# Two expert groups instead of three in layer 1, and a new written-out order of the background work, in a two-layer perceiver kernel

## The chip, the cores and the metric

The kernel runs on one core of a Trainium2 chip. The metric is the device time of one execution in microseconds (us), as the median of several runs. A core has five engines that run their own instruction queues in order and wait for one another by semaphores: TensorE (PE in the profile, with its weight loads as PEld), VectorE (DVE), ScalarE (ACT), GpSimd (POOL) and SyncE (SP, which here only issues DMAs).

## The reference

The input is `x` (4 batches of 128 tokens, 128 wide), a context of 2048 tokens for each batch, and a mask. Two layers run one after the other; each adds three blocks to `x`, always after a normalisation:

```
x = x + L0_xattn(layernorm(x), ctx)      # 16 heads of 8, 2048 keys
x = x + L0_attn(layernorm(x))            # self-attention, 128 tokens, banded mask, rope
x = x + L0_ffn(layernorm(x))             # router, 8 experts of 512 + 1 shared, gelu, top 2
x = x + L1_xattn(layernorm(x), ctx, mask)
x = x + L1_attn(layernorm(x))            # 16 query heads, one key/value head, causal, rope
x = x + L1_ffn(layernorm(x))             # router, 8 experts of 176 + 2 shared, silu gate, top 2
```

The mixture of experts is computed densely: every expert for every token, weighed by the gate (zero for experts not chosen). The layer-1 expert is

```
eo = einsum(silu(x @ wg[e]) * (x @ wu[e]), wd[e]);  y = sum over e of gate[e] * eo + shared
```

All of it is float32 at the reference's accuracy; attention scores are made from bfloat16 parts that add up to it.

## The kernel before

**One list sets every order.** `PLAN` is a flat list of items such as `("score", n, half, kt, bank)` or `("up1", g, i, k)`. Each engine's program walks the same list and issues its own part of each item, so the list fixes the order on every queue at once. What an item waits for is written in the item's code (semaphores); PSUM tiles are claimed in list order from two rings: `tiles` (three tiles of 512 columns: pT0, pT1, pX) and `scores` (two of 1024 columns: pS0, pS1). An item that claims a tile waits until the one that had this tile before has been emptied.

**Numbering.** `n` is 0 to 3 for the batches' cross-attention in layer 0 and 4 to 7 in layer 1. Self-attention runs in "turns": turn 0 is batches 0 and 1 of layer 0 together, turn 1 is batch 2, turn 2 is batch 3; turns 3, 4 and 5 are the same for layer 1. `FG` gives the groups of batches for the experts: layer 0 has (0, 1) and (2, 3), layer 1 has (0, 1), (2) and (3).

**Stages.** The list is `opening0() + units(0) + middle() + units(1) + ending()`.

- The opening loads, projects keys and values of batch 0 and makes the first row maxima.
- `units(layer)` are eight units, two for each batch (half of the heads each), of 16 steps. A step makes a block of scores (`score`, TensorE, line 698; in layer 1 the mask is added by a product at line 694), its exponential (ScalarE, line 1005), row maxima for the next unit (`max`: TensorE line 656, VectorE line 1290 or, with the mask, 1292) and weighs the values (`pv`, line 709). `background(layer)` puts other items into these steps at (unit, step): the next batch's keys (`key`, `split`, done by VectorE or GpSimd) and values (`val`), the end of the batch before (`take`, `xturn`, `xback`, `xout`: copy out, transpose and normalise, transpose back, output projection and addition to `x`), masks (`mask`, `mload`), and the self-attention of the first three batches.
- Self-attention of a turn: `stats`, `apply`, `turn` (normalisation and a transpose, line 600), `aq`, `ak`, `av` (projections), `swapq`, `swapk` (rope), `stq`, `stk` (stacked bfloat16 parts, eight of each or one; the copies are on ScalarE or on VectorE, line 1216), and for each batch `amax` (row maxima, four of them, line 1338), `aneg`, `ashift` (line 664), `attend`, `apv`, `aturn`, `aback`, `aout` (addition at line 1373).
- Experts: for a group `stats`, `apply`, `turn` of its norm `("f", layer, g)`, then `route` (router logits on TensorE, some 23 small operations on VectorE, lines 1388 to 1429), in layer 0 `gt` (transposed gates, line 815). Layer 0: `up0` (gelu at line 1090) and `down0` (line 841). Layer 1: `up1` makes the gate's and the up projection's tile (line 858, one from each ring), ScalarE the silu (1101), VectorE the product (1466, `hidden1`), for two halves of 88 rows; `down1` is line 869, and VectorE weighs its result into `acc` (1441, `weigh`, one operation for each batch). `fin` adds it to `x` (1452, 1454).
- `middle()` mixes the self-attention of batches 2 and 3 and the experts of layer 0 (group 0, then group 1 beside the first row maxima of layer 1). `mix(a, b)` spreads two lists over one another evenly; `CUTS` says how many expert items go to each part.
- `ending()` mixes expert group 0 of layer 1 with the self-attention of batches 2 and 3. Batch 2's self-attention is followed by its own `stats`, `apply`, `turn` and `route` for group 1. Then comes group 1, mixed with the normalisation and router of group 2, and last group 2. Each group's rows are sent out by SyncE.

The lines at which the groups are set and used in the ending:

```
FG = (HALVES, (range(2), range(2, 3), range(3, 4)))
    two += [(("stats", ("f", 1, 1)), ("apply", ("f", 1, 1)), ("turn", ("f", 1, 1))), (("route", 1, 1),)]
    out += mix(second, experts[18:])
    return flat(out) + experts1(2) + [("fin", 1, 2)]
```

## Time and profile before

| | us |
|---|---|
| median of 3 runs (lowest, highest) | 858.55 (856.87, 861.51) |
| the profiled execution's own time | 859.04 |
| its span | 857.2 |
| TensorE busy | 771.9 (90%) |
| TensorE weight loads busy | 492.5 (57%) |
| VectorE busy | 603.5 (70%) |
| ScalarE busy | 464.5 (54%) |
| GpSimd busy | 105.9 (12%) |

The chain that ended last is to 70% TensorE and to 17% VectorE. The mean granted TensorE clock is 0.962 of full speed. DMA moves 45 MB at a mean of 53 GB/s. How to read it: times in a timeline are from the start of the span; a row gives start, duration, engine, source line, operation, output and inputs, the count, and in brackets how long the engine had been idle before it and what ended that. A clock of 1.00 is 2.4 GHz, 0.50 is 1.2 GHz. A share of busy time is a mean over very different stages, which is why the rows below are cut by stage.

### The profile page before, as it was taken

Reading aid. Unit: us, or ns where it says so; the run is one execution under the profiler, and the core shown is the slowest. Engines: PE = TensorE matmul, PEld = TensorE weight load, DVE = VectorE, ACT = ScalarE, POOL = GpSimd, SP = SyncE. Lnnn points to the kernel's source line nnn. Section 1 sums busy time; section 2 is a strip of 40 time slices with the busy share of each in tenths; the row PEclk is TensorE's granted clock in tenths of the full one; section 3 lists DMA queues with packets and bytes.
Section 4 is the critical chain, followed back from the end, with each engine's and each line's share of the span. In section 5 each row is a group of like instructions: output and inputs, shape, how many; then the busy total and the mean of one; then the engine's idle time right before and its main releaser. Section 6 shows DMA issues by size and latency. Waiting matters only on the chain.

```text
span 857.2 us, 20815 instructions
## 1 busy us (share of the span) xinstructions
PE 771.9 (90%) x8299; PEld 492.5 (57%) x8299; DVE 603.5 (70%) x1536; ACT 464.5 (54%) x663; POOL 105.9 (12%) x117
## 2 busy tenths in 40 slices
PE   7989999998998978775989999999999999887777
PEld 3235656654656754553765566566556666554566
DVE  7888889788787454435678977877887774454654
ACT  4336676674656846554434656556546556443332
POOL 2611020030100006015003001200200000000000
PEclk9989999999999999997998999999999999985999
DMA  7723505315160000630006300450360400000000
GB/s 261 128 58 60 91 2 93 58 29 100 23 232 2 2 11 4 100 88 26 1 15 102 83 2 1 111 89 2 67 101 9 128 2 2 2 1 1 7 0 8
DMA packets 17234, 45.08 MB, mean 53 GB/s; under 512 B 6939, under 2 KB 7963, under 8 KB 16283
## 3 DMA queue, kind: packets, MB, share of 16 engines
q1 hardware_dynamic: 15123, 35.59, 20.9%
q0 software_dynamic: 1152, 4.19, 1.8%
q10 hardware_dynamic: 864, 3.96, 1.2%
q8 instruction: 67, 1.10, 0.5%
q14 instruction: 28, 0.23, 0.1%
HBM read 18.30 MB, written 0.26 MB: 22 GB/s over the span
## 4 chain that ended last, share of the span: by engine, by line
PE 70%; DVE 17%; issue 6%; ACT 5%; POOL 1%; SPq 0%; DVEq 0%; DMA 0%; ACTq 0%; POOLq 0%
PE pO L709 13%; PE pS L698 11%; PE pT L656 7%; PE pS L694 6%; PE pX L656 4%; DVE mx L1290 3%; PE pS L825 3%; PE pT L617 3%; PE pT L841 2%; PE pT L644 2%; PE pT L672 2%; DVE ctx_sb L1466 2%; DVE qst L1312 2%; PE pX L841 2%; DVE pT L1292 1%
## 5 line engine op out<-in xcount | busy, mean ns | idle before, releaser
L1005 ACT ACTIVATE p_sb<-pS 128x1024 f32<-128x1024 f32 x136 | 138.3, 1024 | 115.6 <-PE pS L698 109.8
L698 PE MATMUL pS<-qst,big 128*128 128x256 bf16 x1024 | 194.2, 274 | 0.0
L698 PEld LDWEIGHTS pS<-qst,big 128*128 128x128 bf16 x1024 | 96.1, 98 | 88.9 <-issue 21.8
L656 PE MATMUL pT<-big,qst 96*128 96x512 bf16 x341 | 132.2, 388 | 7.7 <-DVE mx L1290 2.7
L1292 DVE CUSTOM_DVE_ANT_0 pT<-pT,mbf 128x512 f32<-128x512 f32 x167 | 114.9, 706 | 31.4 <-PE pT L656 30.0
L1290 DVE TENSOR_REDUCE mx<-pT 128x1 f32<-128x512 f32 x174 | 114.4, 684 | 17.1 <-PE pT L656 15.1
L694 PE MATMUL pS<-identb,mbf 128*128 128x512 bf16 x256 | 98.7, 385 | 0.0
L1005 ACT ACTIVATE ctx_sb<-pS 128x1024 f32<-128x1024 f32 x64 | 65.4, 1024 | 45.5 <-PE pS L698 45.4
L1005 ACT ACTIVATE mbf<-pS 128x1024 f32<-128x1024 f32 x64 | 64.2, 1024 | 28.5 <-PE pS L698 28.4
L1292 DVE CUSTOM_DVE_ANT_0 pX<-pX,mbf 128x512 f32<-128x512 f32 x89 | 62.8, 705 | 14.9 <-PE pX L656 14.6
L656 PE MATMUL pX<-big,qst 96*128 96x512 bf16 x171 | 66.3, 388 | 2.7 <-DVE mx L1292 1.2
L709 PE MATMUL pO<-p_sb,v_sb 128*9 128x128 f32 x2048 | 67.9, 273 | 0.0
L1290 DVE TENSOR_REDUCE mx<-pX 128x1 f32<-128x512 f32 x82 | 56.1, 684 | 8.2 <-PE pX L656 7.6
L709 PEld LDWEIGHTS pO<-p_sb,v_sb 128*9 128x9 f32 x2048 | 49.5, 90 | 18.1 <-issue 17.0
L656 PEld LDWEIGHTS pT<-big,qst 96*128 96x128 bf16 x341 | 33.1, 97 | 28.2 <-issue 6.1
L1101 ACT ACTIVATE ctx_sb<-pS 88x128 f32<-88x128 f32 (+1 forms) x60 | 18.2, 308 | 56.2 <-PE pS L858 52.2
L825 PE MATMUL pS<-xnt,big 128*128 128x256 f32 x144 | 44.6, 409 | 3.5 <-ACT p_sb L1005 1.6
L1567 POOL TENSOR_TENSOR kf<-kf,kp 128x512 f32<-128x512 f32 x14 | 16.2, 1154 | 244.6 <-ACT kf L978 244.3
L1558 POOL TENSOR_TENSOR rstd<-ve,mhalf 128x2 f32<-128x2 f32 (+2 forms) x14 | 9.3, 664 | 220.5 <-DVE ve L1167 220.5
L1292 DVE DVE_READ_ACCUMULATOR2_ANT mx<- 128x1 f32 x256 | 35.7, 139 | 0.1
L709 PE MATMUL pO<-mbf,v_sb 128*9 128x128 f32 x1024 | 34.0, 273 | 0.0
L709 PE MATMUL pO<-ctx_sb,v_sb 128*9 128x128 f32 x1024 | 34.0, 273 | 0.0
(279 smaller groups left out, 1254.9 us busy)
## 6 DMA issues: line engine op xcount, KB each, us to landing
big<-kp SPq DMA_DIRECT2D x384, 64.0 KB, 2.4
mraw<-in_mask POOLq DMA_DIRECT2D x8, 512.0 KB, 5.0
ctx_sb<-in_ctxt ACTq DMA_DIRECT2D x3, 1024.0 KB, 6.8
big<-in_w1t SPq DMA_DIRECT2D x1, 2304.0 KB
big<-in_w2t SPq DMA_DIRECT2D x1, 2304.0 KB
big<-in_wgu SPq DMA_DIRECT2D x1, 1760.0 KB
ctx_sb<-in_ctxt SPq DMA_DIRECT2D x4, 256.0 KB, 6.1
big<-in_wd SPq DMA_DIRECT2D x1, 880.0 KB
```

The source lines that it names most:

```text
L617: mm_(tile[:, cols], w, rhs, start=True, stop=True).then_inc(ready, 1)
L644: ins = mm_(tile[:, i * 128:(i + 1) * 128], ctx_sb[:, a:a + 128], wx("wv"), start=True, stop=True)
L656: mm_(tile[:, :], qst[0:SHIFT, b, p, h % 2, :], kst[kst_no(n, half)][0:SHIFT, pair, kc * 512:(kc + 1) * 512], start=True, stop=True).then_ ...
L694: mm_(o, mb[:, n % 2, k], identb[:, None, :].to_broadcast([128, 4, 128]), start=True, stop=False, skip_group_check=True)
L698: ins = mm_(o[:, i * 256:(i + 1) * 256], kst[kst_no(n, half)][:, p, k], qst[:, b, half * PU + p, :, :], start=(layer == 0), stop=True, ski ...
L709: ins = mm_(out[32 * j:32 * j + VW, (g0 + g) * 128:(g0 + g + 1) * 128], vt[:, 4 * (g0 + g) + j, :], p[:, i, (4 * g + j) * 128:(4 * g + j + ...
L825: mm_(tile[:, 0:256], w1_sb[:, ORDER0[i], k * 128:(k + 1) * 128], xnt[:, columns(FG[0][g])], start=True, stop=True)\
L841: ins = mm_(tile[:, j * 128:(j + 1) * 128], hid0[g][i % 2][:, k, j * T:(j + 1) * T], w2_sb[:, ORDER0[i] * C0 + k, :], start=(j == 0 and k ...
L1005: nc.scalar.activation(p[:, i, :], tile[:, :], ACT.Exp).then_inc(free, 1)
L1101: nc.scalar.activation(silu[0:CW1, m % 2, 0:cols], tile[0:CW1, 0:cols], ACT.Silu).then_inc(free, 1)
L1290: v.tensor_reduce(mx[:, h, kc:kc + 1], tile[:, :], AX.X, ALU.max).then_inc(free, 1)
L1292: v.tensor_tensor_reduce(tile[:, :], tile[:, :], mb[:, n % 2, kc * 512:(kc + 1) * 512], 1.0, -3e38, ALU.add, ALU.max, mx[:, h, kc:kc + 1]) ...
```

## The change

The plan is no longer made by functions but written out. `FG` becomes `(HALVES, HALVES)`: layer 1's experts run in two groups of two batches, so one `stats`, `apply`, `turn`, `route`, 20 `up1`, nine `down1` and one `fin` go (34 items of 1973), and the items of group 1 work on 256 columns where groups 1 and 2 had 128 each. No other item is added or removed.

The opening is the same list as before, as a literal. In the units the order of `score`, `max`, `pv`, `xmax` and `xshift` (622 items in each layer) is unchanged; `AFTER` names for each background item the one of these that it follows. 20 such items of layer 0 and 24 of layer 1 stand elsewhere than before, by one to seven places, and `fill ka3` is put ahead of the last `pv`. `MIDDLE` holds the same items in another order; `ENDING` another order with group 2 left out. The functions `prep`, `background`, `first_maxima`, `opening0`, `expert`, `self_chain`, `singles`, `mix`, `flat`, `middle`, `weave`, `experts1` and `ending` go, and nothing below `PLAN` is changed.

```diff
-FG = (HALVES, (range(2), range(2, 3), range(3, 4)))
+FG = (HALVES, HALVES)
...
+AFTER = {
...
+    ('max', 2, 1, 1, 3): [('key', 3, 0)],
+    ('pv', 1, 1, 15): [('take', 1), ('split', 3, 0), ('key', 3, 1), ('split', 3, 1)],
...
+    ('max', 3, 0, 1, 3): [('aq', 0)],
+    ('score', 2, 1, 3, 1): [('ak', 0)],
...
+    ('score', 3, 1, 14, 1): [('stq', 1, 6), ('route', 0, 0)],
...
+    ('score', 6, 0, 7, 1): [('xback', 5), ('split', 7, 3)],
+    ('max', 6, 1, 5, 1): [('mask', 3, 0), ('mload', 7)],
...
+    ('pv', 7, 1, 11): [('turn', ('f', 1, 0)), ('stq', 4, 5)],
+    ('score', 7, 1, 14, 0): [('stq', 4, 6)],
+    ('score', 7, 1, 14, 1): [('route', 1, 0)],
+    ('score', 7, 1, 15, 0): [('stq', 4, 7)],
+    ('pv', 7, 1, 14): [('fill', 'ka3', 1)],
+}
...
+MIDDLE = [
+    ('take', 3), ('xturn', 3), ('up0', 0, 0, 0), ('gt', 0), ('up0', 0, 0, 1), ('xback', 3), ('up0', 0, 0, 2), ('stk', 1, 0), ('stk', 1, 1),
+    ('up0', 0, 0, 3), ('xout', 3), ('stats', ('a', 2)), ('up0', 0, 1, 0), ('stk', 1, 2), ('stk', 1, 3), ('up0', 0, 1, 1), ('apply', ('a', 2)),
+    ('down0', 0, 0, 0), ('down0', 0, 0, 1), ('turn', ('a', 2)), ('aq', 2), ('stk', 1, 4), ('stk', 1, 5), ('ak', 2), ('up0', 0, 1, 2),
...
+    ('turn', ('f', 0, 1)), ('down0', 0, 8, 0), ('down0', 0, 8, 1), ('fin', 0, 0), ('stats', ('x', 1)), ('apply', ('x', 1)), ('up0', 1, 0, 0),
+    ('up0', 1, 0, 1), ('up0', 1, 0, 2), ('up0', 1, 0, 3), ('up0', 1, 1, 0), ('turn', ('x', 1)), ('key', 5, 0), ('mask', 0, 1), ('xq', 1),
+    ('key', 5, 1), ('up0', 1, 1, 1), ('xstack', 1, 0), ('fill', 'ones', 0), ('xstack', 1, 1), ('route', 0, 1), ('mload', 2), ('split', 5, 0),
+    ('key', 5, 2), ('split', 5, 1), ('gt', 1), ('key', 5, 3), ('down0', 1, 0, 2), ('split', 5, 2), ('down0', 1, 0, 3), ('xstack', 1, 2),
+    ('xstack', 1, 3), ('up0', 1, 1, 2), ('max', 4, 0, 0, 0), ('up0', 1, 1, 3), ('up0', 1, 2, 0), ('split', 5, 3), ('up0', 1, 2, 1),
...
+]
+
+ENDING = [
+    ('take', 7), ('xturn', 7), ('up1', 0, 0, 0), ('up1', 0, 0, 1), ('stk', 4, 0), ('xback', 7), ('xout', 7), ('amax', 1, 2, 0), ('stats', ('a', 5)),
...
+    ('stq', 5, 5), ('stq', 5, 6), ('aturn', 1, 2), ('down1', 0, 4), ('aback', 1, 2), ('stq', 5, 7), ('stk', 5, 0), ('up1', 0, 6, 0),
+    ('up1', 0, 6, 1), ('aout', 1, 2), ('down1', 0, 5), ('amax', 1, 3, 0), ('amax', 1, 3, 1), ('amax', 1, 3, 2), ('amax', 1, 3, 3), ('aneg', 1, 3),
+    ('up1', 0, 7, 0), ('up1', 0, 7, 1), ('down1', 0, 6), ('up1', 0, 8, 0), ('ashift', 1, 3), ('up1', 0, 8, 1), ('attend', 1, 3, 0),
+    ('attend', 1, 3, 1), ('down1', 0, 7), ('up1', 0, 9, 0), ('up1', 0, 9, 1), ('apv', 1, 3), ('aturn', 1, 3), ('down1', 0, 8), ('aback', 1, 3),
+    ('down1', 0, 9), ('aout', 1, 3), ('stats', ('f', 1, 1)), ('apply', ('f', 1, 1)), ('turn', ('f', 1, 1)), ('fin', 1, 0), ('up1', 1, 0, 0),
+    ('route', 1, 1), ('up1', 1, 0, 1), ('up1', 1, 1, 0), ('up1', 1, 1, 1), ('down1', 1, 1), ('up1', 1, 2, 0), ('up1', 1, 2, 1), ('up1', 1, 3, 0),
...
+    ('down1', 1, 7), ('up1', 1, 9, 0), ('up1', 1, 9, 1), ('down1', 1, 8), ('down1', 1, 9), ('fin', 1, 1),
+]
...
+PLAN = OPENING + units(0) + MIDDLE + units(1) + ENDING
```

The old order at the two places where most is changed, as the functions made it, is: at the end of layer 1's units and the start of the ending `turn ("f", 1, 0), ..., route 1 0, stq 4 6, ..., stq 4 7, pv 7 1 14, pv 7 1 15, take 7, up1 0 0 0, xturn 7, fill ka3 1, xback 7, up1 0 0 1, stk 4 0, xout 7, stats ("a", 5)`; and after batch 2's self-attention `down1 0 4, stq 5 6, aout 1 2, up1 0 6 0, stq 5 7, stats ("f", 1, 1), apply, turn, up1 0 6 1, stk 5 0, route 1 1, down1 0 5, amax 1 3 0, up1 0 7 0, amax 1 3 1, up1 0 7 1, amax 1 3 2, down1 0 6, amax 1 3 3, aneg 1 3, up1 0 8 0, ashift 1 3, ..., aout 1 3, fin 1 0, up1 1 0 0, stats ("f", 1, 2), apply, turn, up1 1 0 1, ..., down1 1 4, route 1 2, ...`. In the middle the old order around the gates was `key 5 1, up0 1 1 1, split 5 0, xstack 1 0, xstack 1 1, mask 0 1, mload 2, route 0 1, key 5 2, split 5 1, xstack 1 2, xstack 1 3, key 5 3, gt 1`.

## Rows read from the trace of the kernel before

**Rows 1.** Windows of the stages: us, busy (instructions) of engines, clock, DMA, GB/s.

```profile
...
61.00:302.00 241.00, 229.01 (x3206) 148.25 (x3195) 191.75 (x375) 160.12 (x197) 22.77 (x29) 1.00 0.30 62
302.00:459.00 157.00, 126.65 (x855) 86.90 (x856) 85.96 (x246) 75.60 (x145) 36.67 (x36) 0.93 0.21 39
459.00:737.00 278.00, 274.31 (x3433) 171.41 (x3432) 211.52 (x609) 163.73 (x197) 21.61 (x30) 1.00 0.24 51
737.00:812.20 75.20, 58.96 (x371) 38.55 (x371) 41.48 (x131) 29.06 (x51) 2.73 (x7) 0.80 0.00 1
812.20:857.20 45.00, 32.81 (x239) 28.73 (x239) 22.96 (x88) 13.52 (x43) 0.54 (x1) 0.96 0.02 7
sum 857.20, PE 771.86 PEld 492.47 DVE 603.54 ACT 464.52 POOL 105.91; mean PE 128.64 PEld 82.08 DVE 100.59 ACT 77.42 POOL 17.65
```

**Rows 2.** Timeline around the start of the ending: start, us, engine, line, operation, wait.

```profile
...
738.76 0.60 DVE L1216 TENSOR_SCALAR qst<-pT,cst 96x128 bf16<-96x128 f32 x2
...
739.42 0.66 PE L741 MATMUL pT<-cst,o_sb 128*128 128x128 f32 x4 [1.45 <-DVE qst L1216]
740.12 0.26 DVE L1358 RECIPROCAL rden<-pT 128x16 f32<-128x16 f32 x1 [0.39 <-PE pT L741]
```

**Rows 3.** Timeline from batch 2's last addition to batch 3's shift.

```profile
...
779.59 0.28 DVE L1373 TENSOR_TENSOR x_sb<-pT,x_sb 128x128 f32<-128x128 f32 x1
...
783.94 0.45 PE L600 MATMUL pT<-cst,xn 128*128 128x128 f32 x1 [2.46 <-DVE xn L1175]
...
798.11 0.69 DVE L1338 TENSOR_REDUCE mm_a<-pX 128x4 f32<-128x512 f32 x1
...
799.67 0.22 PE L664 MATMUL pT<-identb,mneg_a 128*32 128x128 bf16 x1 [0.91 <-DVE mneg_a L1299]
```

**Rows 4.** Windows, TensorE alone: us, busy (instructions), granted clock, DMA, GB/s.

```profile
...
777.00:780.00 3.00, 3.00 (x15) 0.50 0.00 0
813.00:816.00 3.00, 0.99 (x9) 1.00 0.13 44
831.00:834.00 3.00, 3.00 (x17) 0.53 0.00 0
408.00:411.00 3.00, 3.00 (x9) 0.58 0.00 0
```

**Rows 5.** Timeline of the old groups 1 and 2 of the experts.

```profile
...
811.91 0.29 DVE L1373 TENSOR_TENSOR x_sb<-pX,x_sb 128x128 f32<-128x128 f32 x1
...
815.01 0.30 PE L600 MATMUL pT<-cst,xn 128*128 128x128 f32 x1 [3.12 <-DVE xn L1175]
...
825.49 0.17 DVE L1392 TENSOR_REDUCE r1c<-pX 128x1 f32<-128x8 f32 x1
...
829.95 0.17 DVE L1429 TENSOR_TENSOR gates<-kf,r1c 128x8 f32<-128x8 f32 x1
...
847.82 0.35 DVE L1441 SCALAR_TENSOR_TENSOR mbf<-pT,gates,mbf 128x128 f32<-128x128 f32 x1 [0.24 <-DVE ctx_sb L1466]
...
849.33 0.35 DVE L1441 SCALAR_TENSOR_TENSOR mbf<-pT,gates,mbf 128x128 f32<-128x128 f32 x1 [0.24 <-DVE ctx_sb L1466]
...
853.74 0.71 PE L869 MATMUL pX<-big,ctx_sb 88*128 88x128 f32 x4 [0.21 <-DVEq L1468]
```

**Rows 6.** Timeline of items for two batches, in the ending's mixed part.

```profile
...
748.55 2.00 PE L869 MATMUL pT<-big,ctx_sb 88*128 88x128 f32 x16
...
750.61 0.59 PE L858 MATMUL pS<-xnt,big 128*88 128x256 f32 x2
...
751.04 0.59 PE L858 MATMUL pX<-xnt,big 128*88 128x256 f32 x2
...
751.75 0.42 DVE L1466 TENSOR_TENSOR ctx_sb<-ctx_sb,pX 88x256 f32<-88x256 f32 x1 [0.35 <-PE pX L858]
```

**Rows 7.** Timeline around the transposed gates in the middle stretch.

```profile
...
396.98 0.81 DVE L1388 TENSOR_TENSOR kf<-kf,r1c 128x16 f32<-128x16 f32 x1
...
399.91 1.01 PE L815 MATMUL pT<-cst,gates 128*9 128x128 f32 x4 [5.86 <-DVE gates L1421]
```

More of the change, by code:

```diff
@@ L137 @@
 CUTS = (14, 28, 48)
+CUTS1 = (10, 18)
 WARM = (10, 6, 17)
@@ L226, in unit @@
+def unit(layer, u):
     n, half = layer * B + u // 2, u % 2
@@ L245, in unit @@
                 out.append(("xshift", *following[0]))
-        out += more.get((u, kt), [])
     return out
 def units(layer):
-    more, out = background(layer), []
     n = layer * B
-    out += [("max", n, 1, h, kc) for _, h, kc in AHEAD]
+    main = [("max", n, 1, h, kc) for _, h, kc in AHEAD]
     for u in range(2 * B):
-        out += unit(layer, u, more)
-    out += [("pv", n + LAST, 1, kt) for kt in (KT - 2, KT - 1)] + [("take", n + LAST)]
-    return out
-def first_maxima(n, others):
-    out, others = [], list(others)
-    for j in range(HU * KC):
-        out.append(("max", n, 0, *divmod(j, KC)))
-        k = -(-len(others) // (HU * KC - j))
-        out += others[:k]
-        others = others[k:]
-    return out + [("xmax", n, 0), ("xshift", n, 0)]
@@ L272, in opening0 @@
-def opening0():
-    out = [("warm", WARM[0]), ("key", 0, 0), ("key", 0, 1), ("constants",), ("stats", ("x", 0)), ("apply", ("x", 0)), ("turn", ("x", 0)),
-           ("key", 0, 2), ("key", 0, 3), ("loads",), ("split", 0, 0), ("split", 0, 1), ("split", 0, 2), ("picks",), ("split", 0, 3), ("xq", 0)]
-    out += [("val", 0, vc) for vc in range(KC)] + [("fill", "kst", 0), ("mload", 0), ("warm", WARM[1])] + [("xstack", 0, p) for p in range(PU)]
-    others = []
-    for p in range(PU, NP):
-        others += [("xstack", 0, p), ("warm", 1), ("warm", 1)]
-    return out + first_maxima(0, others + [("warm", 1)] * WARM[2])
@@ L283, in expert @@
-def expert(g, i):
-    up = [("up0", g, i, k) for k in range(C0) if i < U0]
-    down = [("down0", g, i - 1, b) for b in FG[0][g]]
-    return up[:2] + down + up[2:]
-def self_chain(layer, b, *, maxima=True):
-    def a(*items):
-        return tuple((kind, layer, b, *rest) for kind, *rest in items)
-    out = [a(("amax", 0)), a(("amax", 1)), a(("amax", 2)), a(("amax", 3), ("aneg",)), a(("ashift",)), a(("attend", 0)), a(("attend", 1)),
-           a(("apv",)), a(("aturn",)), a(("aback",)), a(("aout",))]
-    return out
@@ L353, in weave @@
-def weave(n, others):
-    out, others, left = [], list(others), HU * KC
-    while left or others:
-        k = -(-len(others) // left) if left else len(others)
-        if left:
-            out.append(("max", n, 0, *divmod(HU * KC - left, KC)))
-            left -= 1
-        out += others[:k]
-        others = others[k:]
-    return out + [("xmax", n, 0), ("xshift", n, 0)]
-def experts1(g):
-    out = [("up1", g, 0, 0), ("up1", g, 0, 1)]
-    for i in range(1, U1 + 1):
-        up = [("up1", g, i, k) for k in range(C1) if i < U1]
-        down = [("down1", g, i - 1)] if i > 1 else []
-        out += down + up if i == 2 else up + down
-    return out
@@ L374, in ending @@
-def ending():
-    p3 = prep(1, 5)
-    first = [(("xturn", 7),), (("xback", 7),), (("xout", 7), p3[0]), (p3[1], p3[2]), (p3[3],), (p3[4],), (p3[5],), (p3[6],), (p3[7],)]
-    stacks = singles([("stq", 5, p) for p in range(NP)] + [("stk", 5, 0)])
-    second = self_chain(1, 3)
-    two = singles([("fill", "ka3", 1), ("stk", 4, 0)]) + self_chain(1, 2)
-    two += [(("stats", ("f", 1, 1)), ("apply", ("f", 1, 1)), ("turn", ("f", 1, 1))), (("route", 1, 1),)]
-    experts = singles(experts1(0) + [("fin", 1, 0)])
-    out = mix(first, mix(two[:6], experts[:10]))
-    out += mix(stacks, mix(two[6:], experts[10:18]))
-    out += mix(second, experts[18:])
-    out += mix([(("stats", ("f", 1, 2)), ("apply", ("f", 1, 2)), ("turn", ("f", 1, 2))), (("route", 1, 2),)], singles(experts1(1) + [("fin", 1, 1)]))
-    return flat(out) + experts1(2) + [("fin", 1, 2)]
@@ L390 @@
-PLAN = opening0() + units(0) + middle() + units(1) + ending()
+        main += unit(layer, u)
+    main += [("pv", n + LAST, 1, kt) for kt in (KT - 2, KT - 1)]
+    return [item for step in main for item in (step, *AFTER.get(step, ()))]
+PLAN = OPENING + units(0) + MIDDLE + units(1) + ENDING
 def numbered(*kinds):
```

305 lines of the change are left out of this document (190 added, 115 removed), and 14 rows, old and new, of tables (ENDING, MIDDLE).

## The prediction

> **What bounds the kernel now.** I read the busy shares of the page first, then one view of the windows cut at the kernel's own stages [rows 1]. The reader is to see there that the two stretches of cross-attention units are nearly full on TensorE: 229.0 us busy of 241 in layer 0, 274.3 of 278 in layer 1. What is placed differently inside them can win little, because only 12.0 and 3.7 us of idle TensorE are there to win. The idle time lies elsewhere: 30.4 us in the middle stretch (157 us, 126.7 busy), 16.2 us in the ending's mixed part (75.2 us, 59.0 busy) and 12.2 us in the experts at the very end (45.0 us, 32.8 busy). In the mixed part the granted clock is 0.80 on the mean, so even its busy time is stretched. A busy TensorE in these last two stages says little: it holds waits and slow matmuls. The chains of single operations decide there, and the change rebuilds just these two stages.
>
> All sums are made against the profiled execution: 859.0 us, of which the span is 857.2. The median of the runs shown is 858.55, half a microsecond less, and I take that off at the end.
>
> **Step A: the start of the ending.** In the old order the stacked query item `stq 4 6` stands behind `route 1 0` on VectorE, and it holds one of the three PSUM tiles of the ring. So the transpose `xturn 7` waits for it 1.45 us, and the normalisation starts at 740.12, though the router's work had ended by 738.76 [rows 2]. In the new list `stq 4 6` stands ahead of the router and `xturn 7` ahead of the first expert product. The transpose is then done while VectorE still routes, and the normalisation can start at about 738.8: 1.3 us. Bounds: 0, if the chain then waits for the next thing, and 2.6, if the expert products also stop running in the slow stretch that follows. Layer 0 has the same exchange (`stq 1 6`), but there the gates are needed next anyway; I give it nothing.
>
> **Step B: batch 2's own experts leave the mixed part.** The old plan lets batch 2 be an expert group of its own. After its last addition at 779.59 come its statistics, its normalisation, a transpose for which TensorE waits 2.46 us, and a router, all ahead of batch 3's maxima; the four row maxima of batch 3 end at 798.11+0.69, and its shift is turned at 799.67 [rows 3]. From addition to turned shift that is 20 us, largely at 0.50 of the clock: from 777 to 795 six windows of 3 us in a row have it, of which the first is shown [rows 4]. Then 12.5 us more follow to batch 3's addition, which ends at 811.91+0.29 [rows 5]. In the new list the four maxima follow `aout 1 2` and one `down1` directly. VectorE needs one weighing and four reductions of 0.69, some 4 to 5 us with the handshakes; then TensorE runs four up items and one down item before `ashift 1 3`. An up item is two products 0.43 us apart (751.04 less 750.61), so 0.86; a down item for two batches is half of the 2.00 us that the double one takes [rows 6]. That is 4 x 0.86 + 1.0 = 4.4 us at full clock, twice that at half. So the shift is turned 9 to 13 us after the addition instead of 20, and batch 3's addition comes 21.5 (full clock) to 29 us (half clock throughout, the second stretch too) after batch 2's, against 32.3. Two up items and a stack are pulled ahead of `aout 1 2`; that costs 1.5 us or so, as TensorE has gaps there. The gain is between 2 and 9.5 us. I take 6, near the middle: the stalls that kept the clock low for so long (the transpose, the router) are those that go, but the chain of batch 3 itself has stalls left.
>
> **Step C: one group of two batches at the end.** TensorE's streaming is not reduced: 40 products of 128 columns become 20 of 256, and products at full clock cost by columns. What is reduced is VectorE's and ScalarE's share. With 128 columns an expert takes 1.51 us (weighing to weighing, 849.33 less 847.82), set by VectorE: two hidden products, each with a pause of some 0.3 us behind it, and one weighing [rows 5]. Two groups of nine or ten of these, a start for each and a router in between make the 45.0 us. With 256 columns an expert costs VectorE 2 x (0.42 + 0.3) + 0.6, about 2.05 us, and TensorE 4 x 0.43 + 1.0 = 2.7 us [rows 6]. TensorE is then the bound.
>
> The new last stage, counted from batch 3's addition (812.2):
> - Nothing else is left for TensorE until the common normalisation is through. In the old trace it is 2.81 us to the transpose at 815.01, with other VectorE work in it; a second batch adds about as much again as that work took. With transpose and copy the first product starts at about 4.0.
> - The first hidden product is done at 5.5, and `route 1 1` holds VectorE from 5.8. The router took 4.6 us (825.49 to 829.95+0.17), for two batches hardly more. So it ends at 10.4, and three hidden products of 0.75 follow, to 12.7. TensorE does its next three up items meanwhile and then waits, some 4.5 us.
> - From 12.7 the double down item (2.0) and eight experts of 2.7 (21.6) run to 36.3.
> - The tail: from the old last down item's end (853.74+0.71) to the end of the span are 2.75 us; the second weighing and the wider addition make it 3.1.
>
> That is 39.4 us at full clock. But two long waits stand close together here, and the trace shows what waits cost: after the 5.86 us wait in the middle [rows 7] the clock was still 0.58 at 408 to 411, after the shorter router wait of the old ending it was down only for 831 to 834 [rows 4]. So 3 to 11 us at half clock, of which half is lost; I take 3 us lost. 42.4 against 45.0: 2.6 us gained, between 5.6 gained and nothing gained.
>
> The Trainium skill (TensorE: Matmul & The Clock Gate, "Why this matters for your kernels") says that idle gaps between bursts of matmuls put TensorE back to its lower clock and should be avoided in mid-kernel; this speaks against the change, which takes the filler out of the gap ahead of the last group. The trace agrees in one place and not in another: low after 5.86 us of waiting, but still 1.00 in 813 to 816, where TensorE had just waited 3.12 us. By that rule alone the first up items of the last group run slow, which the router's wait hides; what it makes of the items behind the router is the second rival.
>
> **Step D: the middle stretch.** Same items, grouped by another pattern: the self-attention transposes get a down item ahead of them as filler; `mask 0 1` moves out of the way of `route 0 1`; `key 5 3` and two stacks move behind `gt 1`, the transpose of the gates, for which TensorE waits 5.86 us now [rows 7]. The router is slow there, 0.81 us for an operation that takes 0.17 to 0.18 elsewhere, while GpSimd splits keys. Against it: what moves behind `gt 1` is work that stood inside that wait, about 1.7 us of products, at half clock twice as long. For it: a mask of 0.7 us less ahead of the router and fewer splits beside it. The two nearly cancel; the filled transposes are what is left. I take 1.5 us gained, bounds 5 gained (a sixth of the idle 30.4) and 3 lost.
>
> **Step E: the units.** 20 background items in layer 0 and 24 in layer 1 move, by one to seven places of 622. A place is 241/622 = 0.39 us, so none moves by more than 3 us. They belong to queues that have slack (a key's chunk, a stack), but VectorE is at 80% in layer 0, and a stall shifted is a stall. I take 0, bounds 3 either way in layer 0 and 1.5 in layer 1. The opening is the same list. The fills of GpSimd stand elsewhere in the plan but wait for the same events, so they cost nothing; if one blocked a split behind it, that would be a few us of GpSimd, idle for most of the span.
>
> Sum: 1.3 + 6 + 2.6 + 1.5 + 0 = 11.4. 859.0 less 11.4 is 847.6; less the half microsecond to the median, **847 us**.
>
> **Rivals.**
> 1. *The chain of batch 3 is the bound, and stays slow.* Then step B gives its lower end, 2, and C nothing: every router and normalisation is exposed anyway, only at another place. For it: the clock was low over most of 777 to 798, and low clock makes few columns per us. Against it: a normalisation with its wait of 2.46 us and a router of over 4 us leave this part for good, and only the last stage gets a wider one back. 859 less 1.3, 2 and 1: about 854.
> 2. *The last group runs at the lower clock.* Its place is the stretch behind `route 1 1`. If 23.6 us of work at full clock took twice as long, C would lose 23.6 - 5.6 = 18, and the whole would end at about 867, slower. It decides from some 29 us at half clock on: half of that time is lost, 14.4, which is the sum of 11.4 and the 3 already counted. Against it: dense work brought the clock back within 3 to 11 us in the two places shown, and here the work is dense.
> 3. *The new places in middle and units cost.* VectorE's queue is in order, so one operation moved ahead of a row maximum delays a score's tile. By the bounds of D and E, 3 + 4.5: 859 less 9.9 and plus 7.5, about 856.
> 4. *They gain more than counted.* D at its bound and E at 4: 859 less 9.9 and 9, about 840.
>
> **Chances.** Forecast (842 to 852) 0.60; rival 1 0.16; rival 2 0.04; rival 3 0.10; rival 4 0.10. A measurement of this kernel tells 0.5%, 4.3 us, from no change: faster means below 854.3. The forecast and rival 4 lie there, and somewhat over half of 1 and a third of 3: 0.82. Within 0.5%: 0.11. Slower: rival 2 and the tail of 3, 0.07. The range from 838 to 857 leaves out about 2 in 10.
>
> **What would show it.** A: `xturn 7` without a wait on qst. B: from batch 2's to batch 3's addition under 27 us, no router between. C: 256-column products only, experts 2.7 us apart, one router with two waits of TensorE around it, and a last stage of 40 to 44 us. D: the wait for the gates still over 4 us. E: both unit stretches within 3 us of 241 and 278. The prediction is wrong if the last stage is longer than 45 us or if the units move by more than 5.

## The result and the profile after

The new kernel takes 816.82 us (median of 4 runs, 815.29 to 817.94) against 858.7 us for the kernel before, measured beside it: a ratio of 0.951 (95% interval 0.948 to 0.954). That is 42 us faster; 847 was predicted, with 838 as the lower end. The sign was right and the size was not. Four profiles of the experiments below are of disturbed executions: in `e3_ending`, `e10_keys` and `e12_best` the clock was at 0.50 for some 44 us of the opening, which is left out of what is read from them, and that of `e14_att`, at a mean clock of 0.65, is not read.

The page of the new kernel (span, busy time of each engine, and the granted clock in 40 slices):

```profile
span 815.7 us, 20476 instructions
PE 754.7 (93%) x8219; PEld 481.5 (59%) x8219; DVE 593.3 (73%) x1491; ACT 450.0 (55%) x633; POOL 105.6 (13%) x116
PEclk9989999999999999997998999999999999999969
```

TensorE's busy time fell from 771.9 to 754.7 us, 17.2 less, with hardly less to stream; its idle time fell from 85.3 to 61.0, 24.3 less. Both together are the 41.5 us between the spans. Where they went is read from windows cut at the same items as before: units of layer 0, middle up to the first exponential of layer 1, units of layer 1, mixed part up to batch 2's addition, on to batch 3's, last stage. Columns as in [rows 1], where the units of layer 0 and the last stage of the kernel before are shown; its other four stretches are

```profile
302.00:455.70 153.70, 123.35 (x843) 85.30 (x844) 84.03 (x241) 73.84 (x144) 34.79 (x36) 0.94 0.20 38
455.70:737.00 281.30, 277.61 (x3445) 173.01 (x3444) 213.45 (x613) 165.50 (x198) 23.48 (x31) 1.00 0.25 51
737.00:779.90 42.90, 33.55 (x212) 21.69 (x213) 23.51 (x72) 16.73 (x30) 2.18 (x6) 0.83 0.00 0
779.90:812.20 32.30, 25.41 (x160) 16.86 (x159) 17.97 (x59) 12.32 (x21) 0.55 (x1) 0.75 0.01 2
```

and the six of the new one

```profile
61.20:297.80 236.60, 228.31 (x3209) 147.76 (x3201) 192.29 (x377) 159.91 (x197) 22.86 (x30) 1.00 0.30 63
297.80:438.30 140.50, 119.55 (x843) 83.23 (x844) 81.95 (x239) 69.03 (x139) 34.70 (x36) 0.94 0.21 41
438.30:716.60 278.30, 275.21 (x3444) 172.18 (x3442) 214.51 (x616) 165.02 (x198) 23.31 (x31) 1.00 0.25 52
716.60:754.40 37.80, 30.99 (x238) 21.04 (x239) 23.98 (x72) 15.66 (x33) 2.21 (x6) 1.00 0.00 1
754.40:773.05 18.65, 15.29 (x128) 11.07 (x126) 12.36 (x31) 7.37 (x11) 0.00 (x0) 1.00 0.01 1
773.05:815.70 42.65, 34.05 (x166) 26.86 (x166) 19.70 (x68) 10.74 (x24) 0.70 (x1) 0.84 0.02 7
```

| stretch | before | after | gained | predicted |
|---|---|---|---|---|
| units, layer 0 (step E) | 241 | 236.6 | 4.4 | 0 |
| middle (D) | 153.7 | 140.5 | 13.2 | 1.5 |
| units, layer 1 (E) | 281.3 | 278.3 | 3.0 | 0 |
| mixed part to batch 2's addition (A) | 42.9 | 37.8 | 5.1 | 1.3 |
| from there to batch 3's addition (B) | 32.3 | 18.65 | 13.7 | 6 |
| last stage (C) | 45.0 | 42.65 | 2.3 | 2.6 |

(The opening, whose list is unchanged, lost 0.2.) In the ending the clock is 1.00 where it was 0.83 and 0.75 on the mean in the same two stretches before. In the middle the mean clock is 0.94 as it was, and most of that gain, 9.4 us, is idle time of TensorE.

An engine whose queue I had not read tells a part of what the middle won. ScalarE reloads its function table when it changes between exp and gelu or silu, 1.283 us each time. Grouped by line over the middle (the windows above), first of the kernel before, then of the new one (whose lines stand 34 further down); columns: line, engine, operation, count, busy us, mean ns, idle ahead:

```profile
L1090 ACT ACT_TABLE_LOAD x6 | 7.7, 1283 | 0.3
L1005 ACT ACT_TABLE_LOAD x4 | 5.1, 1283 | 0.1
L1070 ACT ACT_TABLE_LOAD x1 | 1.3, 1283 | 0.0
L1148 ACT ACT_TABLE_LOAD x1 | 1.3, 1283 | 0.0
```

```profile
L1124 ACT ACT_TABLE_LOAD x4 | 5.1, 1283 | 0.1
L1039 ACT ACT_TABLE_LOAD x2 | 2.6, 1283 | 0.0
L1104 ACT ACT_TABLE_LOAD x1 | 1.3, 1283 | 0.0
L1182 ACT ACT_TABLE_LOAD x1 | 1.3, 1283 | 0.0
```

Twelve loads become eight. Counted so over the whole span there are 24 in the kernel before and 16 in the new one: four fewer in the middle, four fewer in the mixed part (9 to 5).

### The profile page after: what moved, and what is told of

It reads as the page before. It is cut to its first block, busy times and chain, and to the rows that moved or that the text cites. A ratio compares the mean times of both kernels' runs of the same rounds, so it can differ in the third digit from the quotient of the medians.

```text
span 815.7 us, 20476 instructions
## 1 busy us (share of the span) xinstructions
PE 754.7 (93%) x8219; PEld 481.5 (59%) x8219; DVE 593.3 (73%) x1491; ACT 450.0 (55%) x633; POOL 105.6 (13%) x116
## 4 chain that ended last, share of the span: by engine, by line
PE 73%; DVE 15%; issue 4%; ACT 4%; DMA 1%; POOL 1%; SPq 0%; DVEq 0%; ACTq 0%; POOLq 0%
PE pO L743 13%; PE pS L732 12%; PE pT L690 8%; PE pS L728 6%; PE pX L690 4%; DVE mx L1324 3%; PE pS L859 3%; PE pT L651 3%; PE pT L875 3%; PE pT L678 2%; PE pT L706 2%; PE pT L903 2%; DVE qst L1346 2%; PE pS L892 2%; DVE pT L1326 1%
## 5 line engine op out<-in xcount | busy, mean ns | idle before, releaser
L1326 DVE CUSTOM_DVE_ANT_0 pT<-pT,mbf 128x512 f32<-128x512 f32 x170 | 117.0, 706 | 30.6 <-PE pT L690 28.8
L1324 DVE TENSOR_REDUCE mx<-pT 128x1 f32<-128x512 f32 x171 | 112.7, 684 | 16.3 <-PE pT L690 14.2
L1326 DVE CUSTOM_DVE_ANT_0 pX<-pX,mbf 128x512 f32<-128x512 f32 x86 | 60.6, 705 | 13.2 <-PE pX L690 12.9
L1324 DVE TENSOR_REDUCE mx<-pX 128x1 f32<-128x512 f32 x85 | 58.1, 684 | 8.9 <-PE pX L690 8.3
L1135 ACT ACTIVATE ctx_sb<-pS 88x256 f32<-88x256 f32 x40 | 15.1, 379 | 42.1 <-PE pS L892 37.2
L728 PEld LDWEIGHTS pS<-identb,mbf 128*128 128x128 bf16 x256 | 25.3, 99 | 15.3 <-issue 12.4
```

The lines of the kernel that those rows point to most:

```text
L728: mm_(o, mb[:, n % 2, k], identb[:, None, :].to_broadcast([128, 4, 128]), start=True, stop=False, skip_group_check=True)
L1324: v.tensor_reduce(mx[:, h, kc:kc + 1], tile[:, :], AX.X, ALU.max).then_inc(free, 1)
L1326: v.tensor_tensor_reduce(tile[:, :], tile[:, :], mb[:, n % 2, kc * 512:(kc + 1) * 512], 1.0, -3e38, ALU.add, ALU.max, mx[:, h, kc:kc + 1]) ...
```

## The experiments

Over most of the units, milestones behind a changed stretch keep their distance to the kernel before to a few hundredths of a us, so one trace holds several small tests: the lead over the kernel before is read ahead of a stretch and behind it. Where the clock falls the lead can jump by 1 to 3 us though the list is the same (near 210 and 455 us and all through the ending); the 1.5 us near 210 us, which several kernels lose, are left out.

**The parts alone.** Each takes one part of the new list and leaves the rest as it was.

```diff
 e1_units:  PLAN = opening0() + new units(0) + middle() + new units(1) + ending()   # three groups
 e2_middle: PLAN = opening0() + units(0) + MIDDLE + units(1) + ending()             # three groups
 e3_ending: PLAN = opening0() + units(0) + middle() + units(1) + ENDING             # two groups
 e16_new_old_middle: PLAN = OPENING + new units(0) + middle() + new units(1) + ENDING
```

> Only the background items of the cross-attention units stand in their new places, in both layers; opening, middle, ending and the three groups of layer 1 are the old ones. Theory 1 (the parts add, each as large as its stretch shrank between the two traces: 4.8 us in layer 0's units, 3.0 in layer 1's): 7.8 us less than before, about 851. Theory 2 (the units are as full as step E said, and the shrinkage is an effect of other parts or of one execution): within 3 us of before, 856 to 861.

> Only the middle list is new; units, ending and the three groups are the old ones. Theory 1 (parts add; the middle shrank by 13.2 us between the traces): about 845.5. Theory 2 (the middle gains only what step D said, and the rest came because the units ahead of it hand it a better start): 1.5 to 5 us less, 854 to 857.

> Layer 1's experts in two groups with the whole new ending list; units and middle are the old ones. Theory 1 (parts add; mixed part, batch 3's chain and last stage shrank by 5.1, 13.7 and 2.3 us): about 837.5. Theory 2 (the full clock in the mixed part needs what the new units hand over): the clock falls again after the first expert products, 844 to 850.

> New units and new ending with two groups, but the old middle. If the parts add as each did alone (7.3 and 21.5 of 858.7): 830, and the middle is worth 13 in the new kernel, as its stretch says. If the middle is worth what it brought alone (8.3): 825.

Measured: units 851.5 us (ratio 0.990, 0.986 to 0.994), middle 850.4 (0.990, 0.987 to 0.994), ending 837.2 (0.975, 0.972 to 0.977), all but the middle 831.7 (0.969, 0.967 to 0.972). Units and ending are worth about what their stretches shrank by, 7.3 and 21.5, and together 27. The middle alone brings 8.3, between its two theories, but 13.6 to 14.8 on top of the other two (the new kernel took 818.1 and 816.8 us in two measurements). Its own stretch shrank by 12 to 14 us either way; in the profile of the middle alone, part of it is lost again in the old ending: from the end of the units to the end of the span it took 120.2 us before, 125.4 behind the new middle and 115.1 behind the new units, instruction for instruction the same. The mean clocks of its three stretches were 0.83, 0.75, 0.96; then 0.85, 0.74, 0.86; then 0.97, 0.88, 0.96. That the list just ahead decides this is not shown, and one profile speaks against it: `e6_others` below has the list of `e1_units` from layer 1's units on, and its ending took 123.2 us. Each of these is one execution; the four of the middle alone lie between 846.9 and 854.0 us, and the profiled one is the longest. The new ending took 97.7 to 100.3 us in five profiles (99.1 and 99.2 in the new kernel).

**Grouping against order in the ending.** Two groups, with the mixed part put together by the old functions.

```diff
-    two += [(("stats", ("f", 1, 1)), ("apply", ("f", 1, 1)), ("turn", ("f", 1, 1))), (("route", 1, 1),)]
-... group 2
+... last stage as in the new list; FG[1] = HALVES
```

> Two groups in layer 1 as in the new kernel, but the mixed part of the ending is put together by the old interleaving functions (batch 2's own normalisation and router left out, nothing else reordered); the last stage stands as in the new list; units and middle are the old ones. If the grouping alone brings the ending's gain (normalisation and router gone, wider last stage): within 4 us of the kernel with the whole new ending, about 838 to 842. If the order of the mixed part brings half of it (shorter waits, full clock throughout): 848 to 853, with windows at half clock still to be seen between the two additions of batches 2 and 3. By the prediction's steps B and C alone it would be 850.

Measured 841.6 us (0.981, 0.978 to 0.984): 17.1 of the ending's 21.5 come with the groups. Batch 2's to batch 3's addition, in this kernel and in the one with the whole new ending:

```profile
775.50:796.00 20.50, 16.74 (x139) 12.20 (x137) 12.89 (x33) 7.75 (x12) 0.00 (x0) 0.99 0.01 2
```

```profile
788.10:806.80 18.70, 15.42 (x129) 11.10 (x126) 12.31 (x31) 7.36 (x11) 0.00 (x0) 1.00 0.01 2
```

20.5 against 32.3, at 0.99 of the clock. The order is not quite left alone here: the shorter list comes out of the old interleaving with `up1 0 4 1` ahead of batch 2's scores and no longer between their halves, so two of the four table loads that the ending loses went by that accident. The other two were batch 2's router's own.

**What is the clock's share?** The old plan with fillers in four waits of the ending.

```diff
+            def heat(tile, n):   # n products of 8 rows, 512 columns, into the tile just claimed
 turn(norm):       after the tile is free, ahead of the wait for xn
+                heat(tile, {("f", 1, 1): 10, ("f", 1, 2): 12}.get(norm, 0))
 turn_back(item):  ahead of the wait for on_t
+                heat(tile, 4 if item in (("aback", 1, 2), ("aback", 1, 3)) else 0)
```

> The kernel before, plan unchanged, with filler products of 512 columns put ahead of four waits of TensorE in the ending: 4 each ahead of the transposes of the normalised self-attention output of batches 2 and 3, 10 and 12 ahead of the transposes of the last two groups' normalised rows. They take no tile of their own and their result is overwritten. Theory 1 (the ending's waits cost twice, once as waits and again as half clock behind them): the windows at 0.50 between 776 and 798 go, the time from batch 2's addition to batch 3's falls from 32.3 to 27 to 29 us and the whole by 3 to 6 us, 853 to 856. Theory 2 (the chain of single operations on VectorE and ScalarE sets that stretch, whatever the clock): within 2 us of before, 857 to 861, the fillers adding up to 2.

```profile
780.70:810.65 29.95, 23.81 (x173) 15.38 (x174) 18.00 (x59) 11.93 (x20) 0.55 (x1) 0.94 0.01 2
```

Measured 856.4 us (0.998, 0.994 to 1.001, so no difference shown in the whole). In the trace the stretch between the additions goes from 0.75 to 0.94 of the clock and from 32.3 to 30.0 us. With the same work, then, the clock is worth about 2.4 us there; in the trace of `e1_units`, without fillers, the same stretch took 30.4 us at 0.88. So of step B's 13.7 the clock's share is about 2.4 as far as tested, and the rest came with the work that left, and its handshakes. Theory 1 had counted 3 to 5.

**Single moves.** Two kernels with moves in four stretches each, and two more for the middle.

```diff
 e5_singles: (a) stk 0 4 ahead of max 3 1 3 2; amax 0 0 0, 0 0 1 behind score 3 0 9 0   (b) up0 0 4 1, up0 0 6 2 ahead of attend 0 2 0, 0 3 0
             (c) mask 0 1 behind key 5 0                                              (d) stq 4 6 ahead of route 1 0, xturn 7 ahead of up1 0 0 0
 e6_others:  (a) new units(0) without (a) above   (b) down0 0 0 0, 0 0 1 ahead of turn a 2; down0 0 3 1 ahead of apv 0 2
             (c) key 5 3, xstack 1 2, 1 3 behind gt 1   (d) new units(1)
 e9_amax:    (a) up0 0 2 1, down0 0 1 0, 0 1 1, stk 1 7 ahead of amax 0 2 0   (b) up0 1 1 0 ahead of turn x 1
 e10_keys:   (a) aneg 0 2 to up0 0 4 0 in the new order   (b) split 5 0 behind route 0 1
```

> The kernel before with a few single moves of the new order, in four stretches far apart, read from the trace as the lead over the kernel before at the milestones behind them. (a) Layer 0's units: one key stack (stk 0 4) ahead of two row maxima, and the first two self-attention maxima (amax 0 0 0 and 1) behind the next score instead of directly behind the last key stack. Theory 1 (each move takes away one wait of TensorE for an eviction just asked for): 1.9 us by score 3 0 8. Theory 2 (a stall is only shifted): under 0.4. (b) Middle: the up items that stood between the two halves of a batch's self-attention scores (up0 0 4 1 and up0 0 6 2) go ahead of both halves. Theory 1 (between the halves such an item needs a score tile that the first half's exponential still reads): 1.5 us by batch 2's values and 2.0 more by batch 3's, 3.5 together. Theory 2 (the chain goes on at the speed of another engine): under 1. (c) Router of layer 0's second group: only mask 0 1 moves out of its way: 0.7 to 1.3 by the transpose of the gates; under 0.3 if the router is slow for another reason. (d) Ending, still three groups: only step A (stq 4 6 ahead of the router, xturn 7 ahead of the first up item): 1.3 us by the turn of the normalised batch; 0 if the next thing is late anyway.

> The kernel before with the complement of some of these moves, read in the same way. (a) Layer 0's units all new but for stk 0 4, amax 0 0 0 and 1, which keep their old places: 2.9 us by the end of the units if the moves add (4.8 less 1.9), 4.8 if those three do nothing, under 1 if the others need them. (b) Middle: only fillers, two down items ahead of the turn of the normalised batch 2 and one ahead of its values: 2 to 3.5 us by batch 2's addition if the waits there (1.6 and 1.6 us) are filled; under 0.5 if the chain of batch 2 is bound by VectorE and ScalarE. (c) Router's stretch: only key 5 3 and two stacks go behind the transpose of the gates. Step D counted this as a loss of 1.7 us or more by the first maxima of layer 1; if the router and the splits were in each other's way it is a gain of 1 to 1.6. (d) Layer 1's units all new, ending old with three groups: 2 to 3 us by the end of the units.

> The kernel before with two pieces of the new middle, three groups as before. (a) Ahead of batch 2's first self-attention maximum stand an up item, two down items and the last stack in the new order (up0 0 2 1, down0 0 1 0 and 1, stk 1 7, then amax 0 2 0 and 1) instead of one by one between the maxima. Theory 1 (the maximum stalls TensorE until the last stacks are evicted, and work put ahead of it fills that): 2 to 3.5 us by the up items behind the keys. Theory 2 (that stretch goes at the pace of VectorE, which the order of TensorE's items does not change): under 0.7. (b) One up item more (up0 1 1 0) ahead of the turn of the normalised rows: 1.3 us by the next key's eviction if it fills TensorE's wait there, and still 1 or more at the transpose of the gates if the router waits for TensorE; 0 there if the router waits for the chain of the normalisation.

> The kernel before with two other pieces of the new middle. (a) The stretch of layer 1's first keys: the same items from the negated maximum to the next batch's up items, in the new order (stacks in pairs, key 4 0 earlier, up items in pairs). Theory 1 (keys and up items share two score tiles, and in the old order they alternate so that each waits for the eviction before it): 1.5 to 2.6 us by up0 0 4 0. Theory 2: under 0.5, as ScalarE evicts the same number of tiles. (b) Only split 5 0 goes behind the router of the second group: 1 to 1.4 us by the transpose of the gates if GpSimd's splits slow the router down; under 0.3 if not.

| move | gained behind it | what was left of it later |
|---|---|---|
| e5 (a) stack and maxima | 1.1 | 0.7 |
| e5 (b) two up items | 2.6 and 1.9 | 4.5 |
| e5 (c) mask | -1.0 (router's start), -0.3 (transpose of the gates) | -0.7 (first maxima) |
| e5 (d) step A alone | 2.7 | 2.6 (batch 2's maxima), 3.7 (its addition) |
| e6 (a) the other moves in layer 0 | 3.2 | 3.2 |
| e6 (b) fillers | 1.3 (batch 2's addition) | 0.05 (batch 3's) |
| e6 (c) key and stacks behind the gates | 1.5 (first maximum) | 0.35 |
| e6 (d) layer 1's units | 3.1, of which 1.4 ahead of the first moved item | 3.1 |
| e9 (a), (b) | 1.2, 1.3 | 1.2, 0.35 |
| e10 (a), (b) | 1.1, 2.05 | 0, 1.06 |

The whole times are 851.0, 851.2, 860.5 and 860.2 us; the last two kernels are no faster than the one before. Moves e5 (a), e6 (b), e9 (a) and e10 (a) brought about half of what theory 1 gave them, and the mask alone lost time. (b) of the first stands out: two up items, each moved from between the halves of a batch's scores to ahead of both, bring 4.5 us.

My reason for it, a score tile still in use, was wrong. ScalarE's queue shows the price, here in the new kernel with the two items put back (first fence) and in the new kernel itself (second); columns: start, us, engine, line, operation, operands, wait ahead.

```profile
332.35 1.28 ACT L1039 ACT_TABLE_LOAD   x1
333.64 1.02 ACT L1039 ACTIVATE p_sb<-pS 128x1024 f32<-128x1024 f32 x1
334.68 1.28 ACT L1124 ACT_TABLE_LOAD   x1
335.98 0.47 ACT L1124 ACTIVATE v_sb<-pS,sm_sb 128x256 f32<-128x256 f32 x1
336.35 0.25 ACT L1086 CAST mbf<-pT 96x128 bf16<-96x128 f32 x1
336.62 1.28 ACT L1039 ACT_TABLE_LOAD   x1
337.91 1.02 ACT L1039 ACTIVATE p_sb<-pS 128x1024 f32<-128x1024 f32 x1
```

```profile
330.91 1.28 ACT L1039 ACT_TABLE_LOAD   x1
332.20 1.02 ACT L1039 ACTIVATE p_sb<-pS 128x1024 f32<-128x1024 f32 x1
333.12 0.25 ACT L1086 CAST mbf<-pT 96x128 bf16<-96x128 f32 x1
333.27 1.03 ACT L1039 ACTIVATE p_sb<-pS 128x1024 f32<-128x1024 f32 x1
335.71 0.58 ACT L1062 COPY o_sb<-pT 128x512 f32<-128x512 f32 x1 [1.41 <-PE pT L743]
```

One gelu between two exponentials costs two table loads, 2.57 us, in the chain of the batch: exp to exp takes 4.27 us with it and 1.07 without (the gelu itself takes another 0.47). The kernels with this move have eight loads in the middle, the others twelve. The Trainium skill (ScalarE: Activation LUTs, "Table sets: the hidden batching unit") says to batch activations by table set; the trace agrees, with 1283 ns for each load.

**Do the pieces add up?**

```diff
 e11_first:      new order up to ashift 0 2 and from fin 0 0 on; the score halves and what lies around them old
 e13_first_att:  e11_first with e5 (b)
 e14_att:        the kernel before with e5 (b) only
 e15_new_no_att: the new kernel with up0 0 4 1 and up0 0 6 2 back between the halves
```

> The kernel before with the new middle but for the two pairs of self-attention scores, which keep an up item between their halves, and the items around them in the old order. Theory 1 (the pieces add: the whole new middle gained 12.8 us by the trace of the kernel with the middle alone, the two up items 4.5): 8.3 us by the end of the middle. Theory 2 (most of the gain came from there, since a late score stalls all behind it, and the rest does little alone): under 5.

> The kernel with the new order around the self-attention scores (11.4 us of moves that gained only 3.0 by the end of the middle), plus the two up items put ahead of both halves of the scores, which alone brought 4.5. Theory 1 (the two up items block the chain, and what the other moves win can only be kept once they are gone): 9 to 12 us by the end of the middle, of which 6 or more between the first half of batch 2's scores and batch 3's addition. Theory 2 (the pieces overlap, the rest of the new middle lies elsewhere): 6 to 7.5, the sum of the two or less.

> The kernel before with the two up items alone moved ahead of both halves of the scores, nothing else. By theory 1 4.5 us by batch 3's values, and since no later wait is touched the whole is 4 to 5 us faster, 854. By theory 2 (a gain ahead of the router's wait is kept, but the clock behind that wait and the old ending give or take as much) 856 to 860 as the median, though the 4.5 us are there at batch 3's values.

> The new kernel with only these two up items put back between the halves. Theory 1: 5 to 6.5 us slower than the new kernel, 822 to 823. Theory 2 (they matter only in the old surroundings): under 2 us slower, 817 to 819.

Measured: 855.7 us without the two items (0.997, 0.994 to 1.000), 847.9 with them (0.987, 0.984 to 0.990), 854.9 with them alone (0.994, 0.991 to 0.997), and 824.8 for the new kernel that lacks them (0.961, 0.957 to 0.965). In the middle of the trace: 3.0 us gained without, 11.6 with; the new kernel loses 3.9 there without them, and 6.7 to 7.9 in the median of its runs. The 8.3 that theory 1 gave the kernel without the two items did not come; theory 1 of the kernels with them holds: the other moves win 4.3 us ahead of the scores, of which 1.3 are lost in them, and they are kept only when the loads are gone. Of these 4.3, single moves account for 1.2 (e9 (a)) and 1.1 (e10 (a)); the rest was not taken apart. Of the 8.6 between the two kernels 5.9 are in the scores of the two batches; 2.7 come behind the transpose of the gates, where their lists are the same. There, 11 us from the gates on, in the kernel before, without the two items, with them, and in the new kernel:

```profile
400.90:411.90 11.00, 10.30 (x39) 8.39 (x39) 1.86 (x5) 3.54 (x6) 1.82 (x3) 0.56 0.00 1
```

```profile
395.90:406.90 11.00, 10.72 (x36) 7.08 (x37) 2.06 (x5) 4.46 (x8) 2.92 (x3) 0.50 0.00 0
```

```profile
389.70:400.70 11.00, 9.57 (x52) 7.01 (x52) 2.81 (x7) 5.49 (x10) 2.92 (x3) 0.86 0.00 1
```

```profile
384.60:395.60 11.00, 9.57 (x56) 7.01 (x56) 2.81 (x7) 5.48 (x10) 2.92 (x3) 0.90 0.00 1
```

One ran at 0.50 throughout (36 products), the other at 0.86 (52). What decides it, with the same list on either side of the gates, these runs don't tell. It is not the loads alone: `e6_others`, which keeps all twelve, ran at 0.86 in these 11 us too.

**A version that beats both.** Fillers in waits of the new kernel, and the last router earlier.

```diff
 e8_heat_new: turn_gates(1): + heat(tile, 20) ahead of the wait for gates;  down1(1, 1): + heat(tile, 11) ahead of the wait for hidden1
 e12_best:    17 and 5 of them, + heat(tile, 7) ahead of the wait of ashift's line for ("xshift", 4, 0);
-    ('up1', 1, 0, 0), ('route', 1, 1),
+    ('route', 1, 1), ('up1', 1, 0, 0),
 e17_new_again: the new kernel;  e18_best_again: e12_best, the two side by side
```

> The new kernel with the same kind of filler in two waits: 20 ahead of the transpose of the gates of layer 0's second group (a wait of 6.45 us now, and half clock for 3 us behind it) and 11 ahead of the first double down item of the last group (a wait of 2.43 us now, and half clock for 6.9 us behind it). Theory 1 (half clock behind a wait costs half of its length where TensorE is the bound): 3.4 us less in the last stage and up to 1.5 less in the middle, 812 to 814. Theory 2 (VectorE and ScalarE set the pace of the last group's experts too): within 1.5 us of the new kernel, 815.5 to 818.5.

> The new kernel with fillers in three waits (17 ahead of the transpose of the gates, 7 ahead of the first shift of layer 1, 5 ahead of the first double down item of the last group) and the last router ahead of the last group's first up item instead of behind it. Theory 1 (waits of TensorE cost again as half clock where TensorE is the bound behind them, and the last router's start sets the last group's): the fillers bring 4 us in all, 1 more than in the kernel with two of them, and the router 1.3: 811 to 812. Theory 2 (what is left there goes at the pace of VectorE): 813 to 815, as the kernel with two fillers.

> The new kernel again, unchanged, beside the next one on the same chip: 815 to 818, whatever the theory; it gives the measure for the next.

> The new kernel with the three fillers and the earlier last router again. Theory 1 (half clock behind the waits costs time in three stretches, and the last group starts when its router does): 3 to 5 us under the new kernel in the same call. Theory 2 (the difference seen between calls was the chip's): within 1.5 us of it. In its trace, the last stage behind batch 3's addition: 38 to 39.5 us by theory 1, against 42.7 in the new kernel.

Measured 813.9 us with two fillers (0.946, 0.943 to 0.949), 812.9 with three and the router (0.948, 0.945 to 0.950); side by side 818.1 for the new kernel (0.953, 0.949 to 0.957) and 812.9 for this one (0.947, 0.942 to 0.951). Theory 1 holds for two of the three places. The fillers at the gates bring 1.6 us; those ahead of layer 1's first shift nothing. The last stage, in windows and in TensorE's queue:

```profile
774.50:813.00 38.50, 32.23 (x171) 24.77 (x171) 19.72 (x69) 10.76 (x24) 0.70 (x1) 0.90 0.02 8
...
785.34 1.25 PE L629 MATMUL pT<-mhalf 128*8 128x512 bf16 x5
786.62 2.05 PE L911 MATMUL pT<-big,ctx_sb 88*128 88x128 f32 x16
788.51 0.60 PE L899 MATMUL pS<-xnt,big 128*88 128x256 f32 x2
```

38.5 us where the new kernel has 42.7 in both its profiles: the double down item takes 2.05 and not 3.69, and the up items behind it 0.60 and not 1.06. With eleven fillers and the old place of the router (`e8_heat_new`) the stage takes 40.7; the rest of the 4.2 came with the earlier router and fewer fillers.

## Why the prediction was wrong, by its steps

The sum gave 11.4 us of gain, and the spans differ by 41.5. The missing 30 are in D (11.7), B (7.7), E (7.4) and A (3.8). In D and E the mechanism was wrong; in A and B it was right, and a term was mis-sized or left out.

**Step A** (1.3, at most 2.6; found 5.1). `xturn 7` waits 0.80 us for ScalarE's copy now and no longer for `qst`, as named. With the old ending the move alone is worth 2.7 up to batch 2's maxima, just above the upper bound, because the products behind the transpose ran at full clock; by batch 2's addition it is 3.7, with that stretch at 0.95 of the clock and not at 0.83. What the step did not count is `up1 0 4 1`, which stood between the halves of batch 2's scores. ScalarE in the kernel before:

```profile
765.90 1.28 ACT L1101 ACT_TABLE_LOAD   x1
767.19 0.38 ACT L1101 ACTIVATE ctx_sb<-pS 88x256 f32<-88x256 f32 x1
767.59 1.28 ACT L1005 ACT_TABLE_LOAD   x1
```

Two table loads; without them and without the move (`e4_groups`) the stretch took 39.2 us for 42.9, so the two gains do not simply add. The clock of the stretch went from 0.83 to 1.00.

**Step B** (6, between 2 and 9.5; found 13.7). The mechanism is right: no normalisation and no router between the additions. Mis-sized is the time that stays, 21.5 us at full clock to 29 at half; it was 18.65, at 1.00 throughout. Its first term, 9 to 13 us from the addition to the turned shift, adds four up items and a down item to the four maxima; they run on two engines side by side, and it took 5.5 us. Its second, 12.5 us or more at half clock, came out at 13.2; the old trace already has that part at 1.00, so the 16 us that the upper bound gave it had no ground. And the low clock ahead of it [rows 4] was carried over although the waits that came with it were the ones taken away.

**Step C** (a stage of 42.4 us; found 42.65). Products of 256 columns only, experts 2.62 us apart, one router with TensorE waiting on both sides of it:

```profile
775.42 0.49 PE L634 MATMUL pT<-cst,xn 128*128 128x128 f32 x2 [3.13 <-DVE xn L1209]
776.42 1.16 PE L892 MATMUL pS<-xnt,big 128*88 128x256 f32 x2 [0.51 <-ACTq L995]
783.03 0.59 PE L892 MATMUL pT<-xnt,big 128*88 128x256 f32 x2
786.05 3.69 PE L903 MATMUL pT<-big,ctx_sb 88*128 88x128 f32 x16 [2.43 <-DVEq L1502]
789.53 1.06 PE L892 MATMUL pS<-xnt,big 128*88 128x256 f32 x2
793.84 0.59 PE L892 MATMUL pS<-xnt,big 128*88 128x256 f32 x2
```

The two waits and the slow stretches behind them (776 to 783, hidden by the router, and 786 to 793) are the ones counted; the 3 us booked as lost were there, and with the fillers and the earlier router 4.2 could be had back. The mechanism is right; that the stage came within 0.3 us is luck in part, as the same list took 41.2 to 42.7 us in other kernels. The Trainium skill, in the section cited in the prediction (TensorE: Matmul & The Clock Gate, "Why this matters for your kernels"), says that gaps between bursts put the clock down; the trace agrees here after both waits, of 3.13 and 2.43 us.

**Step D** (1.5, at most 5; found 13.2) is the worst. I compared what TensorE waits for and what VectorE does, and called the list "the same items, grouped by another pattern". ScalarE's queue was not read: its 12 table loads stood in the trace of before, and the new list takes out four, all in the chain of the two batches. The upper bound, a sixth of the idle 30.4 us, rested on no row; 9.4 of them are gone. The term for moved work, 1.7 us lost behind the gates, was wrong as well: alone it is a gain of 0.35. The fillers, which I took for the gain, bring 0.05 alone. The wait for the gates is still there, 6.45 us: the router's operations still take up to 1.17 us while GpSimd splits keys, and the router as a whole 7.4 us for 7.6.

**Step E** (0, bounds 3 and 1.5; found 4.4 and 3.0, outside both). "A stall shifted is a stall" is the sentence that failed. In layer 0 the moves take items away from directly behind the one whose eviction they need: in the last 60 us of its units TensorE had waits of 1.4, 0.7, 0.6 and 0.6 us; the longest now is 0.5. Idle time in that layer fell from 12.0 to 8.3. In layer 1 it fell only from 3.7 to 3.1, and 1.2 of the 3.0 us came in the first 5, more than 100 us ahead of the first moved item. There the kernel before was still at half clock (columns as in [rows 4]), and the new one ran at full clock from its first exponential on:

```profile
456.00:459.00 3.00, 3.00 (x13) 0.61 0.66 105
```

Layer 1's moves are thus worth 1.7 here and 2.0 in `e1_units`, still above the bound of 1.5. The gain of all the moves is shown, and of one group of three (1.1); which of the others count was not tried.

**The rivals.** The fourth, more gain in the middle and units, points the right way, but its 840 is 23 us too long: the middle gained 13.2 and not 5, the units 7.4 and not 4, and steps A and B, which it left as forecast, 11.5 more. The second, a last group at the lower clock, held for 7 us and not for 29. The first and the third did not come about.

## What to carry to other kernels

Where ScalarE serves two streams, read its queue for table loads before anything else: one activation of another kind between two exponentials of a chain costs 2.57 us here, and moving its product ahead of both removes it. Gains of separate moves did not add here until the item that blocked the chain was out of it, so test a move with the others in place too. Do not carry the clock of an old trace over to a stretch whose waits the change removes.

## What was not expected of the hardware

The same instructions took 115.1, 120.2 and 125.4 us in the old ending, with mean clocks of 0.94, 0.86 and 0.83 over it; what decides the clock there is not shown. The new ending, with fewer waits, stayed within 97.7 to 100.3. Five products that compute nothing, put into a wait, bring the item behind it from 3.69 to 2.05 us.
